# An attention and mixture-of-experts layer: the last q rows in five pieces, and an experts' list of 64 blocks and 8 half blocks

### Which function is being tuned?

```python
qkv = conv2d(ln(x), w_qkv)                            # 1x1, 768 channels
agg = conv2d(conv2d(qkv, w_dw, padding=2, groups=768), w_pw, groups=96)
q, k, v = relu(q), relu(k), [v, 1]                    # 64 heads of 8: 32 of qkv, 32 of agg
vk  = einsum('bgdn,bgen->bgde', v, k)
out = einsum('bgde,bgen->bgdn', vk, q)
out = out[:, :, :8] / (out[:, :, 8:] + 1e-15)         # the denominators
x   = x + batchnorm(conv2d(out, w_proj))
t   = tokens(x)                                       # 32768 x 256
h   = layernorm(t)
probs = softmax(h @ gate_w + gate_b)
idx   = argmax(probs)                                 # one expert for each token
pos   = rank of the token in its expert; kept = pos < 5120
y   = relu(buf @ w1[e] + b1[e]) @ w2[e] + b2[e]       # buf: the tokens of expert e
t   = t + nan_to_num(y * prob * kept)
```

### Which lines change?

The convolved q rows of the last chunk come back in five pieces, where they came in three; the last two pieces hold one pair of groups each. The loads of x for the next image and for the residual are issued ahead of most of these pieces. The first denominators use the rows of three of the four chunks first, and the fold of the projection (`fold(1)`) and the bias pass (in `out`) come after them. One variance moves up in the order. The experts' list has 64 entries of 512 slots and 8 of 256, each with its own code behind the loop; an expert's remainder of at most 256 slots goes to the small ones.

```diff
-NIT = QUADS + NE - 1
+NIT = QUADS + NE
+PART = TILE // 2
@@ image
         ph["conv"](t, 0)
-        if t + 1 == NCHUNK:
-            ph["fold"](1)
...
+    ph["den"](0)
+    ph["fold"](1)
     ph["out"]()
-    ph["den"](0)
...
+        if more and s == 1:
+            ph["var"](0)
...
-        if more and s < NT:
+        if more and 1 <= s < NT:
             ph["var"](s)
@@ sync: end of an image
-                    if p == 4:
-                        q_back(1, 0, 3)
-                    if p == 6:
-                        q_back(1, 4, 5)
-                q_back(1, 6, 7)
-                if more:
-                    load_x(b, 0)
-                load_x2(0)
+                    if p == 1:
+                        if more:
+                            load_x(b, 0)
+                        load_x2(0)
+                    if p in (2, 4, 6):
+                        q_back(1, p - 2, p - 1)
+                q_back(1, 6, 6)
+                q_back(1, 7, 7)
@@ dens
-                    for par in range(2):
-                        for c in range(4):
+                    there, late_ = ((0, 1, 2), (3,)) if r == 0 else ((0, 1, 2, 3), ())
+                    for par, c in [(i, c) for cs in (there, late_) for i in range(2) for c in cs]:
@@ experts
-            last = NIT - 2 - (NIT - 2) % 4
+            last = QUADS - 2 - (QUADS - 2) % 4
...
+        def tiles(n, off=0):
+            return 4 if n is None or n + off < QUADS else 2
...
-                sp.dma_start(rows[par][:, :, :], D["slots"][bass.ds(listed(1, m) * TILE, TILE), :]
-                             .rearrange("(p j) d -> p j d", j=4))\
+                sp.dma_start(rows[par][:, 0:nj, :], D["slots"][bass.ds(listed(1, m, nj == 4) * (128 * nj), 128 * nj), :]
+                             .rearrange("(p j) d -> p j d", j=nj))\
...
-                            last = mm(Hb[f % 4][:, :], w1[par][hw][:, k, 128 * f:128 * f + 128], rowt[par][hx][:, k, :],
+                            last = mm(Hb[f % 4][:, 0:128 * nj], w1[par][hw][:, k, 128 * f:128 * f + 128],
+                                      rowt[par][hx][:, k, 0:128 * nj],
...
-                    for j in range(2 * i, 2 * i + 2):
+                    for j in range(nj // 2 * i, nj // 2 * i + nj // 2):
```

More of the change, by code:

```diff
@@ L471, in q_back @@
                 def q_back(h, first, last):
-                    for p in (last - 1, last):
+                    for p in range(max(first, last - 1), last + 1):
                         hold(sp, qe_out[p % 2], (b * 8 + 4 * h + p // 2) * 16 + 32)
@@ L1231, in _, with also, then @@
             here = [0]
-            def then(ins):
+            def also(ins):
                 here[0] += 1
                 ins.then_inc(sched_link, 1)
+            def then(ins):
+                also(ins)
                 dve.wait_ge(sched_link, here[0])
@@ L1240, in _ @@
             line = lambda a: a.rearrange("p (o n) -> p o n", o=1)
-            full_, upto = kt[:, 0:NE * NSB], kt[:, 128:128 + NE * NE]
-            count, ends = kt[:, 256:256 + NE], kt[:, 272:272 + NE]
+            begun, filled = kt[:, 0:NE * NSB], kt[:, 128:128 + NE * NSB]
+            upto, upto_one = kt[:, 256:256 + NE * NE], kt[:, 320:320 + NE * NE]
+            count, fulls, ones_, ends, ends_one, less = [kt[:, 384 + 16 * n:392 + 16 * n] for n in range(6)]
             past, base = kt[:, 512:512 + NIT * NE], kt[:, 1536:1536 + NIT * NE]
+            past_one, mine = kt[:, 2304:2304 + NE * NE], kt[:, 2432:2432 + NE * NE]
@@ L1244, in _ @@
             who, begin = kt[:, 2560:2560 + NIT], kt[:, 2688:2688 + NIT]
-            then(V.tensor_tensor(grid3(full_, NE), column(carry[:, :]).to_broadcast([128, NE, NSB]), grid3(c_["block_at"], NE),
+            who_one, at_one, halves = [kt[:, 2816 + 16 * n:2824 + 16 * n] for n in range(3)]
+            also(V.tensor_scalar(less, carry[:, :], float(PART), None, ALU.subtract))
+            then(V.tensor_tensor(grid3(begun, NE), column(carry[:, :]).to_broadcast([128, NE, NSB]), grid3(c_["block_at"], NE),
@@ L1246, in _ @@
                                  ALU.is_gt))
-            then(V.tensor_reduce(column(count), grid3(full_, NE), AX.X, ALU.add))
-            then(V.tensor_tensor(grid3(upto, NE), line(count).to_broadcast([128, NE, NE]), grid3(c_["upto"], NE), ALU.mult))
+            also(V.tensor_tensor(grid3(filled, NE), column(less).to_broadcast([128, NE, NSB]), grid3(c_["block_at"], NE),
+                                 ALU.is_gt))
+            then(V.tensor_reduce(column(count), grid3(begun, NE), AX.X, ALU.add))
@@ L1249, in _ @@
+            then(V.tensor_reduce(column(fulls), grid3(filled, NE), AX.X, ALU.add))
+            also(V.tensor_tensor(ones_, count, fulls, ALU.subtract))
+            then(V.tensor_tensor(grid3(upto, NE), line(fulls).to_broadcast([128, NE, NE]), grid3(c_["upto"], NE), ALU.mult))
+            also(V.tensor_tensor(grid3(upto_one, NE), line(ones_).to_broadcast([128, NE, NE]), grid3(c_["upto"], NE), ALU.mult))
             then(V.tensor_reduce(column(ends), grid3(upto, NE), AX.X, ALU.add))
+            also(V.tensor_reduce(column(ends_one), grid3(upto_one, NE), AX.X, ALU.add))
@@ L1253, in _ @@
             then(V.tensor_reduce(column(who), grid3(past, NIT), AX.X, ALU.add))
[L1254 to L1258, removed]
+            also(V.tensor_reduce(column(begin), grid3(base, NIT), AX.X, ALU.max))
@@ new lines, in _ @@
+            then(V.tensor_reduce(column(who_one), grid3(past_one, NE), AX.X, ALU.add))
+            also(V.tensor_tensor(begin, c_["step"], begin, ALU.subtract))
+            then(V.tensor_tensor(grid3(mine, NE), line(c_["expert"]).to_broadcast([128, NE, NE]),
+                                 column(who_one).to_broadcast([128, NE, NE]), ALU.is_equal))
+            also(V.scalar_tensor_tensor(begin, who, float(NSB), begin, ALU.mult, ALU.add))
+            then(V.tensor_tensor(grid3(mine, NE), grid3(mine, NE), line(fulls).to_broadcast([128, NE, NE]), ALU.mult))
@@ new lines, in _ @@
+            also(V.scalar_tensor_tensor(halves, begin[:, QUADS:NIT], 2.0, c_["odd"], ALU.mult, ALU.add))
+            then(V.tensor_reduce(column(at_one), grid3(mine, NE), AX.X, ALU.add))
+            also(V.tensor_scalar(keep[:, 0, 0:QUADS], who[:, 0:QUADS], float(NE - 1), None, ALU.min))
+            then(V.scalar_tensor_tensor(at_one, who_one, float(NSB), at_one, ALU.mult, ALU.add))
+            also(V.tensor_scalar(keep[:, 1, 0:QUADS], begin[:, 0:QUADS], float(NE * NSB), None, ALU.min))
+            then(V.scalar_tensor_tensor(halves, at_one, 2.0, halves, ALU.mult, ALU.min))
@@ L1261, in experts @@
+            also(V.scalar_tensor_tensor(keep[:, 0, QUADS:NIT], who[:, QUADS:NIT], float(NE - 1), who_one, ALU.min, ALU.min))
+            then(V.tensor_scalar(keep[:, 1, QUADS:NIT], halves, float(2 * NE * NSB), None, ALU.min))
 def experts(nc, keep, D):
@@ L1327, in is_block, with moved @@
             return n is None or 0 <= n + off < NIT
+        def tiles(n, off=0):
+            return 4 if n is None or n + off < QUADS else 2
+        def moved(q):
+            return q * 64 if not isinstance(q, int) else 64 * min(q, QUADS // 2) + 32 * max(q - QUADS // 2, 0)
         @block.sync
@@ L1331, in _, with listed @@
             sp.dma_start(ident[:, :], D["con"][:, CON["ident"][0]:CON["ident"][1]]).then_inc(id_in, 16)
-            def listed(kind, m):
+            def listed(kind, m, four=True):
                 cell = keep[0:1, kind, m:m + 1] if isinstance(m, int) else keep[0:1, kind, bass.ds(m, 1)]
-                return sp.value_load(cell, min_val=0, max_val=(NE - 1, NE * NSB)[kind])
+                return sp.value_load(cell, min_val=0, max_val=(NE - 1, NE * NSB if four else 2 * NE * NSB)[kind])
             def load_w1(m, par):
@@ L1367, in step @@
                 if is_block(n, 2):
-                    load_rows(m + 2, par)
+                    load_rows(m + 2, par, tiles(n, 2))
                 if is_block(n, 0):
@@ L1391, in step @@
                     hold(pool, rows_in[par], q * 16 + 16)
-                    nc.gpsimd.tensor_copy(pick[four][:, :], rows[par][:, :, CH + NE]).then_inc(picked, 1)
+                    nc.gpsimd.tensor_copy(pick[four][:, 0:tiles(n)], rows[par][:, 0:tiles(n), CH + NE]).then_inc(picked, 1)
                 if is_block(n, -2):
-                    hold(pool, res_in[par], q * 64)
+                    hold(pool, res_in[par], moved(q))
                     hold(pool, clean, m - 1)
-                    nc.gpsimd.tensor_tensor(res[par][:, :, :], res[par][:, :, :], val[par][:, :, :], ALU.add).then_inc(added, 1)
+                    nj = tiles(n, -2)
+                    nc.gpsimd.tensor_tensor(res[par][:, 0:nj, :], res[par][:, 0:nj, :], val[par][:, 0:nj, :], ALU.add)\
+                        .then_inc(added, 1)
                     hold(pool, added, m - 1)
-                    for j in range(4):
+                    for j in range(nj):
                         nc.gpsimd.indirect_dma_start(
@@ L1402, in step @@
```

(74 more changed lines are left out.)

33 lines of the change are left out of this document (18 added, 15 removed).

### What did one profiled run look like?

One profiled execution on the slowest core, in us unless ns is written; L12 is line 12 of the kernel. 1 busy time (PEld: TensorE's weight loads), 2 busy tenths in 40 slices (PEclk: granted clock), 3 DMA queues, 4 the chain that ended last, 5 costly groups with the idle time before them and its releaser, 6 DMA issues. The chain is left out here.

```text
span 5974.2 us, 98072 instructions
## 1 busy us (share of the span) xinstructions
PE 5320.7 (89%) x32868; PEld 4397.5 (74%) x32868; DVE 3529.0 (59%) x5720; ACT 2846.7 (48%) x4642; POOL 2429.5 (41%) x1947
## 2 busy tenths in 40 slices
PE   6988898998998999889899899879999999999975
PEld 4766676776676777667677677668888888888864
DVE  4456556556655755655665575556666666666642
ACT  2334343433433434333444343337666666776642
POOL 2332442433433334143343343334555556555540
PEclk9999999999999999999999999989999999999986
DMA  5863334324424423332432442434444444444339
GB/s 170 243 196 108 125 108 126 122 82 147 145 77 138 140 83 130 115 129 90 133 119 75 150 136 81 131 99 135 159 144 154 159 153 159 158 152 134 112 99 405
DMA packets 514858, 824.21 MB, mean 138 GB/s; under 512 B 53197, under 2 KB 375318, under 8 KB 512400
## 3 DMA queue, kind: packets, MB, share of 16 engines
q1 hardware_dynamic: 457360, 698.98, 36.2%
q0 software_dynamic: 39680, 86.67, 4.4%
q10 hardware_dynamic: 17408, 33.56, 1.5%
HBM read 510.92 MB, written 331.11 MB: 141 GB/s over the span
## 5 line engine op out<-in xcount | busy, mean ns | idle before, releaser
L572 POOL TENSOR_TENSOR toep<-dwt,pwt 128x512 f32<-128x512 f32 x512 | 687.4, 1349 | 982.3 <-PE V L727 952.2
L1437 PE MATMUL H<-rowt,w 128*128 128x512 f32 x3408 | 838.4, 403 | 59.3 <-ACT hid L1506 51.6
L1449 PE MATMUL Y<-w,hid 128*128 128x256 f32 x6816 | 820.0, 280 | 0.0
L1437 PEld LDWEIGHTS H<-rowt,w 128*128 128x128 f32 x3408 | 644.9, 192 | 230.2 <-ACT hid L1506 72.3
L1449 PEld LDWEIGHTS Y<-w,hid 128*128 128x128 f32 x6816 | 807.5, 188 | 0.1
L672 PE MATMUL G<-xn,wq 128*128 128x512 f32 x1536 | 687.0, 603 | 32.3 <-DVE grid L1093 14.3
L727 PE MATMUL V<-conv_hi_a,toep_hi_a 128*128 128x256 f32 x2048 | 623.1, 304 | 87.1 <-issue 87.1
L727 PE MATMUL V<-conv_in,toep_hi_a 128*128 128x256 f32 x2048 | 597.5, 292 | 0.0
L672 PEld LDWEIGHTS G<-xn,wq 128*128 128x128 f32 x1536 | 288.7, 193 | 384.4 <-issue 330.8
L727 PEld LDWEIGHTS V<-conv_hi_a,toep_hi_a 128*128 128x128 f32 x2048 | 397.3, 194 | 118.7 <-issue 118.1
L1396 POOL TENSOR_TENSOR res<-res,val 128x1024 f32<-128x1024 f32 x71 | 301.8, 4251 | 374.0 <-DVE val L1542 372.4
(11 more groups left out here) (205 smaller groups left out, 11478.4 us busy)
## 6 DMA issues: line engine op xcount, KB each, us to landing
spill<-grid SPq DMA_DIRECT2D x192, 578.0 KB, 2.8
conv_in<-spill SPq DMA_DIRECT2D x384, 289.0 KB, 4.2
w1s<-in_w SPq DMA_DIRECT2D x71, 1024.0 KB
w2s<-in_w SPq DMA_DIRECT2D x71, 1024.0 KB, 5.9
xt<-in_x SPq DMA_DIRECT2D x128, 512.0 KB, 3.9
slots<-q SPq DMA_DIRECT2D x81, 536.0 KB, 10.0
rows<-slots SPq DMA_DIRECT2D x71, 536.0 KB, 3.6
q_rows<-qe SPq DMA_DIRECT2D x128, 256.0 KB, 2.5
```

Of the source, the lines that this page charges most:

```text
L572: nc.gpsimd.tensor_tensor(matrices(n // 2)[0][:, n % 2, :, :].rearrange("p q (c s) -> p q c s", c=8), dwt[:, t_ % 2, g, :].rearrange("p (q ...
L1437: last = mm(Hb[f % 4][:, :], w1[par][hw][:, k, 128 * f:128 * f + 128], rowt[par][hx][:, k, :], start=k + hw + hx == 0, stop=k + hw == 2)
L1449: last = mm(Yb[i][:, 256 * (j % 2):256 * (j % 2) + 256], hid[par][hh][:, f, 128 * j:128 * j + 128], w2[par][hw][:, f, :], start=f + hh + h ...
```

### How fast was the old version?

| | before |
|---|---|
| median of 3 runs | 5971.23 us (5954.09 to 5973.67) |
| profiled execution, its own time | 5976.05 us |
| its span | 5974.2 us |
| TensorE busy | 5320.7 us (89%) |
| VectorE, ScalarE, GpSimd busy | 59%, 48%, 41% |
| TensorE busy, 0 to 4024 us (mixer) | 3531.39 us |
| TensorE busy, 4024 to 5750 us (experts) | 1668.32 us |
| TensorE busy, 5750 to 5974 us (last stage) | 121.01 us |
| TensorE waiting for the last q rows, 6 images | 53.9 us, longest 9.7 |

### What was predicted before the run?

The prediction took TensorE to set the pace in the experts' part, ScalarE second, and TensorE to stand still at each image's end. Sum: 5971 - 51 (list) - 5 (closing chain) - 36 (image ends) = 5879 us, range 5845 to 5918.

### Did it help?

Faster: a run takes 1.1% less time than it did.

| | before | after |
|---|---|---|
| median of 5 runs | 5966.5 us (5954.09 to 5973.67) | 5899.21 us (5888.04 to 5917.65) |
| ratio, 95% interval | | 0.9887 (0.9866 to 0.9908) |
| profiled execution, its own time | 5976.05 us | 5917.65 us |
| its span | 5974.2 us | 5915.8 us |
| first image's first denominator product | 446.87 us | 441.48 us |

The kernel is 67 us faster (0.0113 x 5966.5; 55 to 80 us by the interval). An entry of 512 slots is called a block here and in what follows, one of 256 a part.

The account below looks back on a forecast made before the run.

Parts of the forecast that it names:

- Seven blocks of 24.5 us leave the list: Experts' list: going from 71 blocks to 64 saves 7 x 24.5 = 171 us, with TensorE setting the pace.
- A part takes 15 us: Experts' part: each of the 8 half-size entries takes 15 us, 120 us in all, so 51 us less.
- About 5 us less behind the last part: End of the experts' list: the closing chain after the last part is half as long, about 5 us less.
- The last rows land 1 to 1.5 us sooner: End of each image: a last q piece of half size, no loads beside it, lands 1 to 1.5 us sooner.
- The denominators start 1 to 2 us sooner because the bias pass moves behind them: End of each image: with ScalarE's bias pass moved behind them, the first denominators start 1 to 2 us sooner after the landing.
- The fold leaves the busy convolution, 1 to 2 us: End of each image: four fold products move from the busy convolution into the wait on the reciprocals, 1 to 2 us.
- The longer computation of the list hides behind the last scatters: Before the experts' part: computing the longer list should cost nothing, hidden behind the last scatters.
- The price named for the other side: Slower case: a part lasts as long as a block, +25 us, and early rows bring nothing: 5996 us; slower 0.03.

### Why was the prediction right in its direction and its range, and where it missed?

The kernel was forecast at 5879 us (5845 to 5918) and took 5899.21, 67 us less than before; the forecast was 92 less than its starting value of 5971. The main cause of the gain is twofold, and each half was measured alone: the list of 64 entries of 512 slots (blocks) and 8 of 256 (parts) brings 32 us (ratio 0.9946), the end of the images 25 us (0.9958). Their forecasts were 56 and 36 us.

- *Seven blocks of 24.5 us leave the list.* Right: blocks take 24.7 to 24.9 us in every trace, and TensorE sets that pace.
- *A part takes 15 us.* This is the step that failed. It took 18.7 us in the trace, 25.6 us more over the seven steps from the first part to the eighth; 23.8 of these fall in the first three steps, and the last four take 15.5 us on average. The work was sized about right: 12.3 us of TensorE as forecast, and ScalarE's passes over half the columns take 0.49 us instead of the forecast 0.42. What the sum of each engine's work left out is a wait that runs through four engines: ScalarE needs the second weights; these stood in the DMA queue behind the load of rows; that waited for GpSimd's copy of the token numbers; and GpSimd came to it only after its scatter had landed, up to 7.0 us. In blocks of 24.5 us TensorE waited 42.1 us in 1200, in the parts 33.8 in 131. With the second weights asked for first, and the parts given buffers that don't wait for the landing, the kernel took 5872.57 us (ratio 0.984), with a part at 16.6 us; with either edit alone it took 5897.06 and 5901.75 us, which its runs don't tell from 5899.21. Of the 25.6 us, 14.2 are thus shown to be this chain (the seven steps fell from 130.6 to 116.4 us). What keeps a part at 16.6 us is open, and so is what it costs the first steps that GpSimd still adds and scatters full blocks in them, 4.3 us for each addition.
- *About 5 us less behind the last part.* Too small: from the last entry's exponentials to the end of the span are 217.0 us after and 238.8 before, 21.8 us less, where a part for a block (24.5 - 15) and the 5 us make 14.5.
- *The last rows land 1 to 1.5 us sooner.* Right at its upper edge: 8.5 us after the first denominator product, not 10.0, on average over the 8 images. With the pieces and the early loads of x alone it was 9.0.
- *The denominators start 1 to 2 us sooner because the bias pass moves behind them.* The size was right (5.1 to 3.7 us after the landing), the reason was not: with the pieces and the early loads of x alone, and the bias pass still ahead, they start 3.65 us after the landing. The early x lets the pass finish before the wait.
- *The fold leaves the busy convolution, 1 to 2 us.* At the lower edge: the order of fold, denominators and bias pass adds about 1 us an image to the 2.6 that the pieces and the early x bring (483.9 and 484.8 us an image, from 487.4). For 8 images the trace has 28 us, the timing of this half alone 25 (16 to 35), the forecast was 36. The fold and the second denominators do fill the wait on the reciprocals (33.3 us before, 4.1 after, for 8 images), but TensorE's waits for VectorE just behind it grow by 21.2 us, so most of it is taken back.
- *The longer computation of the list hides behind the last scatters.* Borne out: with the list alone changed, 162.9 us pass from the last image's first denominator product to the list's first entry (3857.48 to 4020.43), and 165.8 before (3858.48 to 4024.30).

The price named for the other side, a part as dear as a block, did not come about on average: 18.7 against 24.5 us.

### What carries over to other kernels?

When a step is halved, look for what isn't halved in its round: not only the engines' work, but the longest loop of waits through queues that run in program order. Halving a block that has 24.5 us for such a loop can leave it exposed, and the loop may have several links: undoing one let a wait at the next grow and gave less than the runs could tell, where undoing both brought the kernel from 5899.21 to 5872.57 us. So look at where the wait went before the edit is dropped. An early load can do the work of a reordering: what needs the data then finishes inside a wait that was there anyway.

### What did the runs show of the hardware?

GpSimd's issue of an indirect DMA of 128 rows took 1.0 us or 2.7 to 3.0 us, depending on what VectorE did. Timelines of GpSimd and VectorE in the kernel whose parts ask for the second weights ahead of the rows and don't wait for the scatter's landing (5872.57 us):

```profile
5614.25 2.29 DVE L1580 TENSOR_TENSOR w<-w1s,w 128x2048 fp32r<-128x2048 f32 x1 [1.77 <-ACT w L1525]
5614.81 2.66 POOL L1442 DMA_INDIRECT y<-res,pick  x1 [0.88 <-POOL res L1438]
5617.63 2.29 DVE L1580 TENSOR_TENSOR w<-w2s,w 128x2048 fp32r<-128x2048 f32 x1 [1.08 <-ACT w L1525]
5617.77 3.03 POOL L1442 DMA_INDIRECT y<-res,pick  x1 [0.30 <-issue]
...
5620.79 1.81 DVE L1618 TENSOR_TENSOR hid<-act_out,hid 128x256 fp32r<-128x256 f32 x5
5621.10 1.04 POOL L1451 DMA_INDIRECT res<-y,pick  x1 [0.30 <-issue]
```

Both long issues lie over a subtraction of VectorE of 128x2048 elements that reads two operands from SBUF. The short one lies over subtractions of 128x256, which also read two, but take 0.4 us each. In the experts' part of this trace the 26 issues that lie over such a long subtraction for 1.5 us or more took 2.4 to 3.1 us, the 444 that lie over none 1.0 to 1.5. The Trainium skill, in the table of "GPSIMD Engine Reference", Specifications, has GpSimd's SBUF interfaces shared with VectorE, with contention where an instruction of VectorE has two SBUF inputs; the trace agrees for the long subtractions, at 1.6 to 2.0 us for each of the two issues shown, and shows little of it for the short ones. So the splitting of a part's weights costs GpSimd's round too, which was not counted in the forecast.

TensorE's granted clock was lower in the parts than in the blocks (view by windows: us, busy us of each engine, granted clock, DMA share, GB/s):

```profile
5250.00:5550.00 300.00, 291.21 (x1851) 260.34 (x1850) 197.94 (x247) 208.57 (x321) 178.60 (x123) 0.99 0.40 130
5565.00:5715.00 150.00, 111.34 (x850) 108.85 (x849) 95.83 (x162) 96.40 (x194) 79.62 (x56) 0.89 0.40 127
```

After waits of 5 to 9 us the first layer's products run longer: 48 of them took 7.78 us behind a wait of 5.13, against about 5.8. The share of the DMA engines is 0.40 in both stretches, so on average the DMA engines were no busier in the parts than in the blocks.
